# Gathering each chunk's adapters and packing their high and low parts into one stationary tile

**Profile.** How to read it: one execution, slowest core, us unless ns; L and a number is a source line. 1 busy time by engine, 2 the same in 40 slices (tenths; PEclk the granted TensorE clock), 3 DMA queues, 4 the chain that set the end, 5 groups by cost and what they waited for, 6 DMA issues and landing times.

```text
span 688.0 us, 8711 instructions
## 1 busy us (share of the span) xinstructions
PE 675.6 (98%) x3156; PEld 549.8 (80%) x3156; DVE 371.6 (54%) x481; ACT 203.6 (30%) x311; POOL 20.8 (3%) x34
## 2 busy tenths in 40 slices
PE   7999999999999999999999999999999999999996
PEld 4888888788887888878888788877888788887875
DVE  4886726726177261863528545285534836258266
ACT  4653422224121241213322133221422124221241
POOL 2100001000010000100001000000001000010000
PEclk9999999999999999999999999999999999999999
DMA  7781200122002020030200310003100030001202
GB/s 254 241 311 57 70 2 1 61 62 71 0 0 89 33 69 0 0 122 2 67 0 0 122 51 18 0 0 122 65 4 0 15 107 1 0 1 46 77 2 62
DMA packets 22426, 37.89 MB, mean 55 GB/s; under 512 B 6626, under 2 KB 8690, under 8 KB 22146
## 3 DMA queue, kind: packets, MB, share of 16 engines
q1 hardware_dynamic: 21842, 36.64, 16.0%
q10 hardware_dynamic: 464, 0.85, 0.4%
q0 software_dynamic: 96, 0.05, 0.0%
HBM read 29.15 MB, written 8.39 MB: 55 GB/s over the span
## 4 chain that ended last, share of the span: by engine, by line
PE 96%; DVE 1%; SPq 1%; issue 1%; DMA 0%; ACT 0%; POOL 0%; DVEq 0%
PE bank L412 46%; PE acc L412 23%; PE bank L463 6%; PE bank L461 6%; PE bank L462 6%; PE bank L378 4%; PE bank L493 4%; PE bank L630 1%; PE bank L627 0%; PE acc L630 0%; DVE y_lo L818 0%; DMA mixw<-mix_w 0%; PE bank L644 0%; SPq L269 0%; SPq L318 0%
## 5 line engine op out<-in xcount | busy, mean ns | idle before, releaser
L412 PE MATMUL bank<-y_hi,ffn 128*128 128x512 f32 x696 | 272.5, 391 | 2.3 <-POOL flags L1081 1.3
L412 PE MATMUL bank<-y_lo,ffn 128*128 128x512 f32 x696 | 270.9, 389 | 0.0
L412 PEld LDWEIGHTS bank<-y_hi,ffn 128*128 128x128 f32 x696 | 130.6, 188 | 31.3 <-issue 3.6
L412 PEld LDWEIGHTS bank<-y_lo,ffn 128*128 128x128 f32 x696 | 130.7, 188 | 27.1
L412 PE MATMUL acc<-hid_hi,ffn 128*128 128x512 f32 x352 | 137.6, 391 | 0.0
L412 PE MATMUL acc<-hid_lo,ffn 128*128 128x512 f32 x352 | 137.0, 389 | 0.0
L827 DVE SCALAR_TENSOR_TENSOR hid<-bank,vecs,gated 128x512 f32<-128x512 f32 x88 | 65.2, 741 | 94.9 <-PE bank L412 94.9
L726 ACT ACTIVATE hid_hi<-hid 128x512 fp32r<-128x512 f32 x88 | 55.6, 632 | 185.5 <-DVE hid L827 179.6
L717 ACT ACTIVATE gated<-bank,vecs 128x512 f32<-128x512 f32 x88 | 60.5, 687 | 131.7 <-PE bank L412 131.7
L833 DVE TENSOR_TENSOR hid_lo<-hid,hid_hi 128x512 fp32r<-128x512 f32 x88 | 60.9, 692 | 66.8 <-ACT hid_hi L726 66.8
L412 PEld LDWEIGHTS acc<-hid_lo,ffn 128*128 128x128 f32 x352 | 66.1, 188 | 13.5
(11 more groups left out here) (145 smaller groups left out, 537.1 us busy)
## 6 DMA issues: line engine op xcount, KB each, us to landing
xc<-x_cols SPq DMA_DIRECT2D x32, 256.0 KB, 3.8
out<-xc SPq DMA_DIRECT2D x32, 256.0 KB, 2.0
xr<-x_rows SPq DMA_DIRECT2D x7, 1024.0 KB, 5.4
xc<-ffn_w SPq DMA_DIRECT2D x4, 768.0 KB, 4.5
w_stage<-ffn_w SPq DMA_DIRECT2D x3, 768.0 KB, 5.5
h<-ffn_w SPq DMA_DIRECT2D x3, 768.0 KB, 4.7
xr<-x_rows SPq DMA_DIRECT2D x4, 256.0 KB, 3.2
per_token<-qw_t SPq DMA_DIRECT2D x1, 1024.0 KB, 7.6
```

The source lines that it names most:

```text
L412: mm = pe.matmul(psum, lhs[k][exact], part if exact else part.bitcast(F32), start=first and k == 0 and part is hi[k], stop=last and k == n ...
```

**Old kernel.**

| | before |
|---|---|
| time, median of 3 runs | 689.15 us (689.09 to 689.25) |
| profiled execution, its own time | 689.86 us |
| span of the profile | 688.0 us |
| TensorE matmul busy | 675.6 us (98%) |
| TensorE weight loads busy | 549.8 us (80%) |
| VectorE busy | 371.6 us (54%) |
| ScalarE busy | 203.6 us (30%) |
| GpSimd busy | 20.8 us (3%) |
| granted TensorE clock | 1.00 |
| share of TensorE in the chain that ended last | 96% |
| DMA packets | 22426, 37.89 MB, 6626 of them under 512 B |

**Reference program.**

```python
def _L0_cond_ref(x, conditions, weights):
    return jnp.einsum('bct,bcd->bdt', x, weights[conditions])

def _L0_ffn_ref(x, gate_w, up_w, down_w, gate_s, up_s, down_s):
    g = jnp.einsum('th,ih->ti', xf, gate_w) * gate_s      # 512 -> 1408
    u = jnp.einsum('th,ih->ti', xf, up_w) * up_s
    out = jnp.einsum('ti,hi->th', jax.nn.silu(g) * u, down_w) * down_s

def _L1_cond_ref(x, W, A, Bm, scalings, adapter_idx):
    H = jnp.einsum('btd,od->bto', x, W)                   # 512 -> 512
    xa = jnp.einsum('btd,brd->btr', x, A[adapter_idx])    # rank 16
    delta = jnp.einsum('btr,bor->bto', xa, Bm[adapter_idx])
    return H + delta * scalings[adapter_idx][:, None, None]

def _L1_ffn_ref(x, weight, bias):       # ternary weights, each token rounded to 8 bits
    return jnp.einsum('bsi,oi->bso', _absmax_act(x), _ternary_weight(weight)) + bias

x = x + _L0_ffn_ref(_L0_cond_ref(x, itok_B_1_198, L0_cond_weights), ...)
x = x + _L1_ffn_ref(_L1_cond_ref(x, ..., L1_cond_scalings, itok_B_0_6), L1_ffn_weight, L1_ffn_bias)
```

**Patch.** The masked product over all adapters goes. At the start the split A and B are written to DRAM, one block per adapter with high and low parts beside each other. For each chunk SyncE reads the eight adapter numbers and gathers the blocks of the eight batches. Four batches (half of the tokens) give 64 rows of high parts and 64 of low parts, which share one stationary tile of 128. The products run over 256 tokens, one half after the other: one product with the high and one with the low part of x1. The mask now keeps the rows of a token's own batch slot, in both the high and the low rows. With B there are two products per half of the tokens instead of three over all: the rounded result, upper and lower rows, meets the high parts of B in all rows; a second tile, with the rounded upper rows above their remainder, meets the low parts of B above its high parts. Staging tiles move to other buffers. The diff, with most of the context and the declarations of semaphores left out:

```diff
@@ -49,6 +49,10 @@
     RANK = P // scalings.shape[0]
+    ADAPTERS = scalings.shape[0]
+    HALF = NB // 2
+    HALVES = (slice(0, TOK // 2), slice(TOK // 2, TOK))
+    LOW = HALF * RANK
     LAG = 2
@@ -81,10 +85,12 @@
         w_lo = sb("w_lo", [P, KD, D], F32R)
-        a_hi = sb("a_hi", [P, KD, P], F32R)
-        a_lo = sb("a_lo", [P, KD, P], F32R)
-        b_hi = sb("b_hi", [P, D], F32R)
-        b_lo = sb("b_lo", [P, D], F32R)
+        a_own = sb("a_own", [P, 2, KD, 2, HALF * RANK], F32R)
+        a_all = a_own[:].rearrange("p s k h r -> p (s k h r)").rearrange("p (a k h r) -> p a k h r", a=ADAPTERS,
+                                                                         k=KD, h=2)
+        b_own = sb("b_own", [P, 2, 2, D], F32R)
         qw = sb("qw", [P, KD, D], BF16)
@@ -99,9 +105,9 @@
         x1_lo = sb("x1_lo", [P, KD, TOK], F32R)
-        xa = sb("xa", [P, TOK], F32)
         xa_hi = sb("xa_hi", [P, TOK], F32R)
-        xa_lo = sb("xa_lo", [P, TOK], F32R)
+        xa_rest = sb("xa_rest", [P, TOK], F32R)
         h = sb("h", [P, KD, TOK], F32)
@@ -110,10 +116,13 @@
         q = sb("q", [P, KD, TOK], BF16)
-        deq = sb("deq", [P, 2, TOK], F32)
-        a_stage = deq[:, 0, :].rearrange("p (k r) -> p k r", k=KD)
-        b_stage = deq[:, 1, :]
+        deq = w_stage[:, 0:2, :]
+        xa = w_stage[:, 2, :]
+        a_stage = h[:, 3, :].rearrange("p (k r) -> p k r", k=KD)
+        a_staged = h[:, 3, :].rearrange("p (k a r) -> p a k r", k=KD, a=ADAPTERS)
+        b_stage = xc[:, 3, :]
         vecs = sb("vecs", [P, 2 * TILES + 2 * KD], F32)
...
@@ -147,6 +157,8 @@
         raw = nc.dram_tensor("raw", (P, TILES, 3, D), F32).ap()
+        a_split = nc.dram_tensor("a_split", (ADAPTERS, P, KD * 2 * RANK), F32).ap()
+        b_split = nc.dram_tensor("b_split", (ADAPTERS, RANK, 3 * D), F32).ap()
         pe_warm = q[:, 0, :]
...
@@ -252,7 +268,7 @@
-        XA_LAST = bank[0]
+        XA_LAST = (bank[0], bank[3])
         ROW_H = (bank[1], bank[2], bank[3], acc[0])
@@ -271,6 +287,9 @@
                           mix_w[bass.ds(w, 1)].rearrange("a c d -> (a c) d")).then_inc(mixw_in[j // 2], 16)
+        def a_cols(s, k):
+            return a_own[:, s, k, :, :].rearrange("p h r -> p (h r)")
         block = ctx.enter_context(nc.Block())
@@ -287,6 +306,32 @@
                 sp.dma_start(xc[:, m, :], x_cols[m * P:(m + 1) * P, tok(c)]).then_inc(xc_in[m], 16)
+            def keep_split():
+                sp.wait_ge(w_lo_done, 2)
+                split_rows = b_split.rearrange("a r x -> (a r) x")
+                sp.dma_start(a_split.rearrange("a p x -> p a x"),
+                             a_all.bitcast(F32).rearrange("p a k h r -> p a (k h r)")).then_inc(ab_kept, 16)
+                sp.dma_start(split_rows[:, 0:2 * D], b_own[:, 0].bitcast(F32).rearrange("p t d -> p (t d)")
+                             ).then_inc(ab_kept, 16)
+                sp.dma_start(split_rows[:, 2 * D:], b_own[:, 0, 1, :].bitcast(F32)).then_inc(ab_kept, 16)
+                sp.wait_ge(ab_kept, 3 * 16)
+            def load_own(c):
+                for j in range(NB):
+                    w = sp.value_load(ad_i[0:1, bass.ds(c * NB + j, 1)], min_val=0, max_val=ADAPTERS - 1)
+                    rows = (j % HALF) * RANK
+                    sp.dma_start(a_own[:, j // HALF, :, :, rows:rows + RANK].bitcast(F32)
+                                 .rearrange("p k h r -> p (k h) r"),
+                                 a_split[bass.ds(w, 1)].rearrange("a p (x r) -> (a p) x r", r=RANK)
+                                 ).then_inc(a_own_in, 16)
+                    rows_of = b_split[bass.ds(w, 1)].rearrange("a r x -> (a r) x")
+                    sp.dma_start(b_own[rows:rows + RANK, j // HALF].bitcast(F32).rearrange("r t d -> r (t d)"),
+                                 rows_of[:, 0:2 * D]).then_inc(b_own_in, 16)
+                    sp.dma_start(b_own[LOW + rows:LOW + rows + RANK, j // HALF].bitcast(F32)
+                                 .rearrange("r t d -> r (t d)"), rows_of[:, D:]).then_inc(b_own_in, 16)
             def store(c):
@@ -344,16 +389,21 @@
             sp.wait_ge(tile_kept, TILES)
-            for m in range(KD):
+            for m in range(KD - 1):
                 load_cols(0, m)
             load_mix(1)
+            keep_split()
+            load_cols(0, KD - 1)
+            load_own(0)
             def steady(c, last):
                     load_mix(c + 1)
+                sp.wait_ge(h_done, c * KD)
+                load_own(c)
                 store(c - 1)
@@ -464,10 +514,14 @@
             def adapter_down(c):
-                for k in range(KD):
-                    pe.wait_ge(x1_lo_done, c * KD + k + 1)
-                    mm = three(bank[XA_BANK][:], a_hi[:, k, :], a_lo[:, k, :], x1_hi[:, k, :], x1_lo[:, k, :],
-                               k == 0, k == KD - 1)
+                pe.wait_ge(a_own_in, (c + 1) * NB * 16)
+                for s, toks in enumerate(HALVES):
+                    for k in range(KD):
+                        if s == 0:
+                            pe.wait_ge(x1_lo_done, c * KD + k + 1)
+                        for x in (x1_hi, x1_lo):
+                            mm = pe.matmul(bank[XA_BANK][:, toks], a_cols(s, k), x[:, k, toks],
+                                           start=(k == 0 and x is x1_hi), stop=(k == KD - 1 and x is x1_lo))
                 mm.then_inc(xa_done, 1)
@@ -477,13 +531,17 @@
                           k == 0, False)
-            def h_adapt(c, m, psum, toks):
+            def h_adapt(c, m, psum):
                 cols = slice(m * P, (m + 1) * P)
                 if m == 0:
+                    pe.wait_ge(b_own_in, (c + 1) * 2 * NB * 16)
+                    pe.wait_ge(xa_top_done, c + 1)
                     pe.wait_ge(xa_lo_done, c + 1)
-                three(psum, b_hi[:, cols], b_lo[:, cols], xa_hi[:, toks], xa_lo[:, toks], False, True
-                      ).then_inc(h_done, 1)
+                for s, half in enumerate(HALVES):
+                    pe.matmul(psum[:, half], b_own[:, s, 1, cols], xa_hi[:, half], start=False, stop=False)
+                    mm = pe.matmul(psum[:, half], b_own[:, s, 0, cols], xa_rest[:, half], start=False, stop=s == 1)
+                mm.then_inc(h_done, 1)
             def ffn_tile(m, psum, toks, q_before):
...
@@ -511,8 +569,8 @@
                         h_base(1, bank[H_BANKS[1]][:], every)
-                        h_adapt(c - 1, 0, bank[H_BANKS[0]][:], every)
-                        h_adapt(c - 1, 1, bank[H_BANKS[1]][:], every)
+                        h_adapt(c - 1, 0, bank[H_BANKS[0]])
+                        h_adapt(c - 1, 1, bank[H_BANKS[1]])
                         pe.wait_ge(hid_done, n + i)
@@ -623,8 +681,11 @@
             c = CHUNKS - 1
-            def adapter_last(a, x, k, first, last):
-                return pe.matmul(XA_LAST[:], a[:, k, :], x[:, k, :], start=first, stop=last)
+            def adapter_last(x, k):
+                for s, toks in enumerate(HALVES):
+                    mm = pe.matmul(XA_LAST[s][:, toks], a_cols(s, k), x[:, k, toks],
+                                   start=(k == 0 and x is x1_hi), stop=(k == KD - 1 and x is x1_lo))
+                return mm
             def row_h(n, k, x, w):
@@ -640,8 +701,10 @@
             def row_adapt(n):
-                for x, b in ((xa_hi, b_hi), (xa_hi, b_lo), (xa_lo, b_hi)):
-                    mm = pe.matmul(ROW_H[n][:], x[:, BLOCKS[n]], b[:], start=False, stop=x is xa_lo)
+                of_half = BLOCKS[n].start // (TOK // 2)
+                for x, b in ((xa_hi, 1), (xa_rest, 0)):
+                    mm = pe.matmul(ROW_H[n][:], x[:, BLOCKS[n]], b_own[:, of_half, b, :], start=False,
+                                   stop=x is xa_rest)
                 mm.then_inc(row_h_done, 1)
@@ -665,18 +728,19 @@
             pe.wait_ge(hid_done, CHUNKS * TILES)
+            pe.wait_ge(a_own_in, CHUNKS * NB * 16)
+            pe.wait_ge(b_own_in, CHUNKS * 2 * NB * 16)
             for k in range(KD):
                 pe.wait_ge(x1_hi_done, c * KD + k + 1)
-                adapter_last(a_hi, x1_hi, k, k == 0, False)
-                adapter_last(a_lo, x1_hi, k, False, False)
+                adapter_last(x1_hi, k)
                 row_h_high(0, (k,))
                 pe.wait_ge(x1_lo_done, c * KD + k + 1)
-                mm = adapter_last(a_hi, x1_lo, k, False, k == KD - 1)
+                mm = adapter_last(x1_lo, k)
             mm.then_inc(xa_done, 1)
             row_h_high(1, range(KD))
-            pe.wait_ge(xa_hi_done, c + 1)
+            pe.wait_ge(xa_top_done, c + 1)
             pe.wait_ge(xa_lo_done, c + 1)
@@ -741,6 +805,7 @@
                 act.activation(xa_hi[:], xa[:], ACT.Copy).then_inc(xa_hi_done, 1)
+                act.activation(xa_rest[0:LOW], xa[0:LOW], ACT.Copy).then_inc(xa_top_done, 1)
             def chunk(c, last):
@@ -774,8 +839,8 @@
                     act.wait_ge(ab_in, 32)
```

(72 more changed lines are left out.)

**Forecast.** TensorE was taken to bound the kernel, busy from start-up to the last rows. 689.2 us less 13.3 us of adapter products plus 1.1 us gave 677 us, range 674 to 684; faster 0.88, same 0.03, slower 0.09.

**Effect.** The edit saved 1.7% of the run time.

The changed kernel takes 676.93 us (676.6 to 677.4) against 689.12 us before, a ratio of 0.9827 with a 95% interval of 0.9815 to 0.984: 12.2 us less. The spans of the two profiled executions are 12.8 us apart: the profiled execution of the kernel before took 689.86 us, a little over its median.

What follows compares the result with a forecast made beforehand.

Steps and rivals of the forecast that it cites:

- seven chunks in the loop: Adapter products in the steady loop: 3.73 us a chunk instead of 5.44, 1.71 us less each, 12.0 us less over seven.
- last chunk: Adapter products of the last chunk: 1.3 of the 1.7 us counted as gain, as VectorE and ScalarE take turns with TensorE.
- larger mask work, start: Larger mask work on VectorE, which may cost 1 us once; the sum adds 1.1 us.
- wait for the first gather: Start: SyncE's gather issues end at about 82 us, the first adapter product falls at about 91 us, so in time.
- pitch of a 256-column product: Adapter products on TensorE: 0.117 us apiece, taken from the 32 fp32 mixing instructions in 3.73 us.
- strongest way to slower: Adapter products bound by their 188 ns load: 6.0 us a chunk, first gather some us late, 695 us; slower 0.09.
- 24 issues and eight index reads: First gather on SyncE: about 16 us, from about 66 to 82 us, judged by eight indexed loads in 9.2 us.
- small packets: First gather's 8,192 packets of 64 bytes: about 20 ns of an engine each, about 10 us, in time.

**Why the prediction held, and which of its terms were off.**

**Main cause.** The kernel is bound by TensorE, and the adapter products of a chunk were cut from 24 of 512 columns (0.227 us each, 5.44 us) to 32 of 256 (0.119 us each, 3.8 us). The kernel went from 689.12 to 676.93 us. With these products alone put back to 24 of 512 columns in the seven chunks of the loop, and the gather and everything else of the change left in, it took 687.62 us, and the seven chunks 567.1 us, against 567.3 us before the change and 556.6 us after it. The other 1.9 us lie in the last chunk, whose adapter products were cut too, by 1.7 us at these pitches; with only the loop's products put back, that gain stayed. That chunk was not put back by itself.

**The sum.** The prediction of 677 us was 12.2 us under the time before, and 12.2 us were measured. That the two agree to the tenth is luck: term by term the sum was less exact, and its errors cancelled. The traces are of two single executions that lie 12.8 us apart.

| term | predicted | by the traces |
|---|---|---|
| seven chunks in the loop | -12.0 us | -10.7 us |
| last chunk | -1.3 us | -1.9 us |
| larger mask work, start | +1.1 us | -0.2 us |
| wait for the first gather | 0 | 0 |
| together | -12.2 us | -12.8 us |

The text of the prediction gives 1 us to the masks; for the last 0.1 us of its term it has no source.

**The pitch of a 256-column product: right in size, in part by luck.** The prediction took 0.117 us a product from the 32 mixing instructions, which have 128 columns and an fp32 load each: 3.73 us over 32. Measured are 0.119 us, and a chunk became 1.52 us shorter, not 1.71. Of the 0.19 us, 0.08 us are the 32 products' pitch. The rest lies in the products of 512 columns behind each of the four runs of narrow ones in a chunk: they start 0.23 to 0.24 us apart at first (257.02, 257.26, 257.49 us) where they settle to 0.227, some 0.1 us a chunk in all. What makes them so was not tried.

The row itself was misread in two ways. Its 3.73 us reach to the end of the last mixing product; the product behind it starts earlier, and by the starts the 32 take 157.69 - 154.20 = 3.49 us, 0.109 us each:

```profile
154.20 3.73 PE L378 MATMUL bank<-mixw,xr 128*128 128x128 f32 x32
157.69 0.48 PE L412 MATMUL acc<-hid_hi,ffn 128*128 128x512 f32 x1
```

And what it measured was not a stream of columns. With the changed kernel's products cut to 128 columns the pitch fell only to 0.110 us, the same as in the mixing, and the kernel took 700.95 us. This is a floor, likely that of a load per product: the starts of the loads are 0.11 us apart too, while the second product of each run starts 0.06 us after the first. A stream of 256 columns, 0.108 us by the step from 512 to 256 columns, happens to be as long as this floor. The Trainium skill, "TensorE: Matmul & The Clock Gate", section "LDWEIGHTS (loading the stationary operand)", puts a load, in ns, at its columns over 1.2, an estimate of 107 ns for 128 columns; the 0.110 us of the fp32 loads agrees with it, while bf16 products of the last rows, each with a load of 128 columns too, go at 0.057 us. The same page of the Trainium skill, section "Back-to-back issue gap", has 262 cycles for 256 columns and 518 for 512, an estimate of 109 and 216 ns at 2.4 GHz; the trace has 119 and 227 ns, 10 to 11 ns more for each of these fp32r products. The 131 ns or so that this section gives for 512 columns in a stream of loads and products differ from this trace, which has 227 ns.

**The strongest way to slower did not come.** It held that the 188 ns record of a load would bound the pitch of a 256-column product. It did not: with products of 128 columns the loads start 0.110 us apart, with records of 188 to 192 ns, so they overlap each other as well as the products. The length of the record is not the price of a load; the pitch at which loads follow each other bounds it. But the margin was thin: 0.119 us against a floor of 0.110.

**The gather was in time, with less to spare than forecast.** The prediction let 24 issues and eight index reads take 16 us, by eight issues with an index in 9.2 us, from 66 to 82 us. They took 20.7 us, from 64.9 to 85.6 us, 2.6 us a batch: the two B transfers took 0.5 and 0.3 us and the A transfer of 1,024 small pieces 0.56 us to issue, and what lies between them, the index read with it, about as much again. The last A block landed about 4 us ahead of its use; the prediction had the issues end 9 us ahead of it. With the gather held back by 9.7 us TensorE waited 5.7 us and the kernel took 684.81 us. The first adapter product came 5.3 us later; the granted clock, which had fallen to 0.50 (1.2 GHz) during the wait, added another 2.6 us. The Trainium skill, "TensorE: Matmul & The Clock Gate", section "What's actually happening", states that an idle TensorE falls to 1.2 GHz and earns 2.4 GHz back by activity; the trace agrees.

**The small packets.** The prediction put 20 ns of one engine on a packet, from windows with 256-byte packets, and so 10 us on the 8,192 packets of 64 bytes of the first gather. In the packet records of the changed kernel's trace a packet of 64 bytes took 10.8 ns (65,536 of them, 706 us summed over 16 engines) and one of 256 bytes 17.7 ns, so these 8,192 take the 16 engines 5.5 us. What the prediction left out is the load of B, 256 packets of 4 KB a gather at about 0.30 us each, another nearly 5 us; the two errors cancel. The DMA engines were about half busy while the first gather ran, which took as long as its issues on SyncE. With no gather after the first, and 61,825 packets fewer, the kernel took 676.11 us with an interval that overlaps the changed kernel's, and the six chunks from the second on took the same 474.04 us: beside the products these packets cost nothing that can be seen.

**The masks.** Three operations of 0.68 to 0.69 us each were added on VectorE at 75.7 to 77.8 us. VectorE came to its next work 1.6 us later than before (79.06 against 77.43 us) and was full from 80 to 84 us, but TensorE had tiles to work on: its one pause there was 0.28 us at 77.5 us, against 0.47 us before the change. The 1 us allowed for it was not paid. The 0.2 us by which the first adapter product came earlier mean nothing by themselves, as its start moves by 0.6 us between variants that are alike up to there (90.40 to 91.02 us). The last chunk gave 1.9 us instead of 1.3: of the 1.7 us of product time, 0.4 were expected to be lost to waits between the engines and came through whole; what gave the last 0.2 us was not looked for.

**What to carry to other kernels.**

Where TensorE is the limit, count columns and instructions and price both: a product that carries its own fp32 load took 0.227 us for 512 columns, 0.119 us for 256 and 0.110 us for 128 here, so splitting the tokens keeps the price of a column down to 256 columns and nearly doubles it at 128. Packing two half-empty operands into one stationary tile saves a third of the columns, and is worth a gather if that is issued early: time the issuing queue by its issues, 2.6 us for three transfers and an index read here, and not only the bytes. A late gather can cost more than its wait, as TensorE came back at half clock here (5.3 us of delay became 7.8 us).

**What the hardware showed that was not expected.**

- fp32r products of 128 columns follow each other at 0.110 us, twice the estimated 54 ns of their columns, while bf16 products of the same width go at 0.057 us in the last rows (16 in 0.91 us, in both kernels). In all 28 runs of such fp32r products the second starts 0.06 us after the first and the rest 0.11 us apart, which speaks for the fp32 load as the cause and against slower columns; no run changed the load alone.
- One wait of 5.7 us was enough for the granted clock to fall from 1.00 to 0.50, for some 7 us.
- 57,344 packets of 64 bytes, written into SBUF beside a full TensorE, left its pitch where it was (1.91 us for 16 products with and without them). Such a packet took 10.8 ns of a DMA engine.
